# Weights lifted one state sooner, exponents ahead of gatherings, and a centring that waits for the mean alone

### What is the reference?

```python
def block(x):                      # x (4, 512, 128)
    x = x + layernorm(attn(layernorm(x)))
    x = x + layernorm(ffn(layernorm(x)))

def attn(x):                       # a Mamba block, D_INNER 256, 16 states
    h = layernorm(x) * g + b;  h = h + (h @ sq_w + sq_b)
    u, z = split(h @ in_proj_w);   u = silu(causal_conv(u))
    dt, Bm, Cm = split(u @ x_proj_w)
    delta = softplus(dt @ dt_w + dt_b);  A = -exp(A_log)
    for each t:  hst = exp(delta*A) * hst + delta*Bm*u;  y_t = sum_n hst*Cm
    y = (y + u*D) * silu(z) @ out_proj_w
    return x + res_scale * y * (y @ srw_w + srw_b)

def ffn(x):                        # fp4_linear: blocks of 16 of x and w are
    gate, up = fp4_linear(x, w_gate), fp4_linear(x, w_up)    # rounded to an
    return fp4_linear(silu(gate) * up, w_down)               # FP4 grid
```

### What was edited?

The absolute values of the weights' first two parts move on ScalarE from iterations 2 and 4 to 1 and 3; VectorE's lift of the first part moves from state 3 to state 2. On TensorE three groups of exponents move ahead: the one of iteration 2 ahead of the turning, those of 4 and 6 between the turning and the gathering. In the second layer norm ScalarE's centring, which reads the mean, waits for the operation that writes it instead of for the one behind it.

```diff
@@ ScalarE, in the loop over s
-                if s in (2, 4, 8):
-                    part = (2, 4, 8).index(s)
+                if s in (1, 3, 8):
+                    part = (1, 3, 8).index(s)
                     act.wait_ge(S["wx_ready"], part + 1)
                     act.wait_ge(S["start_ready"], 2 if part < 2 else 3)
                     if part > 0:
@@ ScalarE, after the loop
             for j in range(C):
-                act.wait_ge(S["mv4"], j + 1)
+                act.wait_ge(S["moments4"], j + 1)
                 nc.scalar.activation(zc[:, j], z1[:, j], ACT.Identity, bias=mv345[:, j, 1, 0:1],
                                      scale=-1.0).then_inc(S["zc_ready"], 1)
@@ TensorE, in the loop over s
                     gathered(s - 3)
+                if s == 2:
+                    pe.wait_ge(S["E_ready"], 8 + s)
+                    exponents(4 + s // 2)
                 if s <= NS:
                     turned_strip(s - 1)
+                if s in (4, 6):
+                    pe.wait_ge(S["E_ready"], 8 + s)
+                    exponents(4 + s // 2)
                 if s >= 3 and not ahead:
                     gathered(s - 3)
-                if s in (2, 4, 6):
-                    pe.wait_ge(S["E_ready"], 8 + s)
-                    exponents(4 + s // 2)
@@ VectorE, in the loop over states
-                if state in (3, 5, 9):
-                    part = (3, 5, 9).index(state)
+                if state in (2, 5, 9):
+                    part = (2, 5, 9).index(state)
                     dve.wait_ge(S["wM_ready"], part + 1)
@@ VectorE, moments
                 link(nc.vector.bn_stats(st345[:, j, k], rows))
-                link(nc.vector.bn_aggr(mv345[:, j, k], st345[:, j, k]))
+                nc.vector.bn_aggr(mv345[:, j, k], st345[:, j, k]).then_inc(S[f"moments{3 + k}"], 1)
+                dve.wait_ge(S[f"moments{3 + k}"], j + 1)
```

More of the change, by code:

```diff
@@ L169, in program @@
                  "yg_ready oT_ready oTe_ready oc_ready outsr_ready ot_ready y2s_ready y3_ready r_ready "
-                 "mv3 rs3 z1_ready x1_ready mv4 rs4 zc_ready am_ready rc_ready recip_ready xn_ready hfM_ready lift_ready "
+                 "moments3 moments4 mv3 rs3 z1_ready x1_ready mv4 rs4 zc_ready am_ready rc_ready recip_ready xn_ready hfM_ready lift_ready "
                  "low_ready sc_ready hfqT_ready hfT_ready g_ready th_ready up_ready ud_ready "
```

### Where does the old version spend its time?

One profiled execution on the slowest core, in us unless ns is written; L12 is line 12 of the kernel. 1 busy time (PEld: TensorE's weight loads), 2 busy tenths in 40 slices (PEclk: granted clock), 3 DMA queues, 4 the chain that ended last, 5 costly groups with the idle time before them and its releaser, 6 DMA issues.

```text
span 85.7 us, 1749 instructions; the slowest of 8 cores (84.2 to 85.7 us)
## 1 busy us (share of the span) xinstructions
PE 72.4 (84%) x621; PEld 59.4 (69%) x621; DVE 64.9 (76%) x148; ACT 51.7 (60%) x117; POOL 54.4 (63%) x71
## 2 busy tenths in 40 slices
PE   2993999999989989487599999899889997949830
PEld 2981888646767867375579989697589984639730
DVE  2338559779999799794999999999358765489920
ACT  0932276685879758997979887978730231406130
POOL 6137998000599999999999999960002697084050
PEclk9999999999999999999999999999999999999999
DMA  0968100000268465700000000000000000000002
GB/s 13 166 185 255 36 0 0 0 8 8 61 190 126 143 206 133 128 7 0 0 4 8 0 0 0 0 0 8 0 0 0 0 0 0 0 4 8 0 0 61
DMA packets 3805, 3.76 MB, mean 44 GB/s; under 512 B 506, under 2 KB 2772, under 8 KB 3796
## 3 DMA queue, kind: packets, MB, share of 16 engines
q1 hardware_dynamic: 3236, 3.17, 14.9%
q10 hardware_dynamic: 560, 0.48, 3.1%
HBM read 3.50 MB, written 0.15 MB: 43 GB/s over the span
## 4 chain that ended last, share of the span: by engine, by line
PE 49%; DVE 18%; ACT 12%; issue 6%; DMA 5%; POOL 5%; POOLq 1%; ACTq 1%; DVEq 0%
PE bank L510 24%; PE bank L594 6%; DMA xs<-in_x 5%; ACT bank L424 4%; DVE hs L905 4%; ACT E L416 4%; ACT hc L432 3%; PE bank L607 2%; PE bank L553 2%; PE bank L544 2%; PE bank L536 2%; POOL sc L349 2%; PE bank L736 2%; POOL rs L344 2%; PE bank L740 1%
## 5 line engine op out<-in xcount | busy, mean ns | idle before, releaser
L510 PE MATMUL bank<-ident 128*128 128x128 f32 x175 | 25.5, 291 | 4.7 <-ACT hc L432 3.1
L510 PEld LDWEIGHTS bank<-ident 128*128 128x128 f32 x175 | 21.1, 150 | 8.2 <-ACT hc L432 4.6
L905 DVE TENSOR_TENSOR_SCAN hs<-bank,h0T,dB 128x256 f32<-128x256 f32 x32 | 21.8, 733 | 0.8 <-ACT bank L424 0.5
L323 POOL TENSOR_TENSOR dB<-du,Bbc 128x512 f32<-128x512 f32 x16 | 20.5, 1297 | 0.0
L424 ACT ACTIVATE bank<-delta,negA 128x256 f32<-128x256 f32 x32 | 14.0, 476 | 3.6 <-DVE hs L905 3.6
L221 POOL TENSOR_TENSOR E<-E,duT 128x512 f32<-128x512 f32 x8 | 10.4, 1295 | 0.0
L416 ACT ACTIVATE E<-bank 128x512 f32<-128x512 f32 x16 | 9.0, 598 | 1.8 <-PE bank L594 1.8
L510 PE MATMUL bank<-ident,hs 128*128 128x128 f32 x64 | 9.7, 274 | 0.1
L510 PE MATMUL bank<-ident,hc 128*128 128x128 f32 x64 | 9.4, 274 | 0.0
L432 ACT ACTIVATE hc<-bank,Ct 128x256 f32<-128x256 f32 x21 | 8.8, 469 | 0.8 <-PE bank L510 0.8
L594 PE MATMUL bank<-diagA,rest 64*128 64x256 f32 x64 | 8.8, 399 | 0.3 <-ACT E L416 0.3
(11 more groups left out here) (156 smaller groups left out, 120.0 us busy)
## 6 DMA issues: line engine op xcount, KB each, us to landing
Bbc<-b_rows SPq DMA_DIRECT2D x7, 256.0 KB, 4.0
head<-in_head ACTq DMA_DIRECT2D x1, 320.0 KB, 5.6
Bbc<-b_rows SPq DMA_DIRECT2D x2, 128.0 KB, 3.6
wraw<-in_w_down SPq DMA_DIRECT2D x1, 176.0 KB, 5.2
xs<-in_x SPq DMA_DIRECT2D x1, 128.0 KB, 2.7
xs<-in_x ACTq DMA_DIRECT2D x1, 128.0 KB, 4.6
wraw<-in_w_gate SPq DMA_DIRECT2D x1, 128.0 KB, 4.8
wraw<-in_w_up SPq DMA_DIRECT2D x1, 128.0 KB, 4.7
```

What stands on the lines that cost most here:

```text
L323: nc.gpsimd.tensor_tensor(dB[:, state % HR], du1[:, :, :], row, ALU.mult).then_inc(S["dB_ready"], 1)
L510: return nc.tensor.matmul(out, src, ident[0:m, 0:m], start=start, stop=stop, is_transpose=True)
L905: nc.vector.tensor_tensor_scan(hs[:, state % HSR, dt], bank[DECAY[state % 2]][:, dt * W:(dt + 1) * W], dB[:, state % HR, dt], h0T[:, q, dt ...
```

### What were the times without the change?

| what | value |
|---|---|
| median of 3 runs | 87.5 us |
| the profiled execution | 87.53 us, span 85.7 us |
| spans of the cores | 84.2 to 85.7 us |
| PE busy | 72.4 us (84%) |
| VectorE busy | 64.9 us (76%) |
| GpSimd busy | 54.4 us (63%) |
| ScalarE busy | 51.7 us (60%) |
| granted TensorE clock | 0.991 to 1.0 |

### What happened to the run time?

Run time stayed within half a per cent, down by 0.31%.

The kernel after takes 87.16 us (median of 22 runs) against 87.47 us before (22 runs): the ratio is 0.9969, with a 95% interval of 0.9956 to 0.9982. So 0.31 us is won, where 0.5 us was forecast. A time here is the median of all executions of a kernel, while a ratio leaves out the disturbed ones (one of before stood at 95.91 us), so a ratio is not quite the quotient of the two times beside it.

The account below looks back on a forecast made before the run. GpSimd, gapless in the scan loop to 55.80 us, was taken to cap the loop, cutting TensorE's roughly 0.9 us to 0.37 us; with 0.1 us from the tail, 87.5 - 0.37 - 0.1 = 87.0 us, range 86.7 to 87.5.

Parts of the forecast that it names:

- Waits for hc and for absolute values end: Scan loop: absolute values taken sooner on ScalarE should end VectorE's waits of 0.64 and 1.26 us; TensorE stood 1.37 us twice.
- End states about 0.9 us sooner: Scan loop: TensorE reaches the end states at about 43.05 instead of 43.97 us, exponents ahead of gatherings saving 0.45 us each.
- Most of it is lost again at GpSimd's scaled weights: Scan loop: TensorE needs scaled weights at 52.82 us, GpSimd hands them over at 52.65, so about 0.13 us is left.
- 0.37 us left at the loop's end: Third part of the weights, ready at 55.86 us for a use at 56.27, cuts a gain of 0.46 to about 0.37 us.
- The centring brings 0.1 us: Second layer norm: the mean is there 0.19 us sooner, but the reciprocal's input step waits for GpSimd's power; about 0.1 us won.
- The rival, slower through GpSimd's products: Scan loop: absolute value ahead of block 10's exponential slips GpSimd about 0.2 us at two blocks; 87.9 us; slower: 0.10.

### Why was the prediction right in sign and range, and where its steps missed?

**The cause of the outcome.** The time fell by 0.31 us (87.16 against 87.47 us, ratio 0.9969) because the scan loop got 0.5 us shorter while the second layer norm got 0.2 us longer. Starts in the loop are counted here on core 4 from TensorE's first exponents, ahead of the loop; its end is read at yg, the first product behind it. The reordering in the loop makes all of the gain: with the centring put back the kernel took 87.02 us against 87.50 us, ratio 0.9943. The earlier centring makes the loss: alone on the kernel before it took 87.67 us against 87.50 us, ratio 1.0019 (1.0003 to 1.0035). 87.0 us was forecast, from 0.37 us won in the loop and 0.1 us behind it. The second term had the wrong sign, and the first was too small by 0.1 us, which made up for a part of it; that the time still came out only 0.16 us from the forecast is in part luck.

**Waits for hc and for absolute values end: right.** The prediction said that ScalarE, taking two absolute values sooner, would end VectorE's two waits (0.64 and 1.26 us) and shorten TensorE's for hc (1.37 us twice). In the kernel after VectorE's are gone, and TensorE's are 0.7 us each; a third one of 0.34 us is new, so TensorE stood 1.73 us for hc instead of 2.74 us.

**End states about 0.9 us sooner: mis-sized.** TensorE's end states of the third quarter were forecast at 43.05 instead of 43.97 us, with the earlier absolute values and the exponents ahead of gatherings (0.45 us each) both counted; measured, the start moved from 22.73 to 22.05 us, 0.68 us. The two savings don't add up: the absolute values and the lift alone brought the start to 22.04 us, the exponents alone to 22.18 us. Either of them already ends ScalarE's wait of 0.45 us for exponents, and in the kernel after ScalarE goes without a wait from 31.68 to 42.79 us while TensorE waits for its hc. So by the trace ScalarE's own work sets the pace there; no run made that work shorter to confirm it. VectorE now waits 0.70 us for these end states, which it did not before, so this is what sets its start into the second half of the loop.

**Most of it is lost again at GpSimd's scaled weights: right as a mechanism.** TensorE's second turning of weights moved by only 0.08 us (31.58 to 31.50), close to the 0.13 us forecast, and it starts 0.06 us behind the end of GpSimd's scaling (51.24 + 0.83 = 52.07, start 52.13). Either half of the reordering alone, the lift or the exponents, brought the yg product 0.49 us forward, as much as both. With GpSimd's work kept but its hand-over removed, and the centring put back, the turning moved to 30.96 us, and yg came at 39.94 us instead of 40.10 us with only the centring put back: 0.16 us of the 0.68 us is shown to be lost there.

**0.37 us left at the loop's end: too little; 0.5 us was measured.** The step that failed took the 0.37 us left to TensorE at the third part of the weights as the gain of the whole loop. TensorE did get about that: it starts on them 0.32 us sooner (56.27 - 21.24 = 35.03 before, 55.34 - 20.63 = 34.71 after). But the chain that ends the loop there is VectorE's. Its scans of states 13 and 14 start 34.26 us after the first exponents before (55.50 - 21.24) and 33.57 us after the change, 0.69 us sooner; TensorE's late turning of state 13 then costs VectorE 0.17 us only, and TensorE's last turning waits for the last scan in either kernel. So 0.5 us came through.

**The centring brings 0.1 us: wrong in sign, it costs 0.2 us.** Centring on the mean alone was to bring forward VectorE's block maxima, and with them its next step, the input of the reciprocal, until that step met GpSimd's power (its operation of 0.7 us that takes the roots of the variances). Two errors stand here. The first is one of size. The reciprocal's input step needs GpSimd's power too, and the time of that hand-over was taken as nothing: in the kernel after the step starts 0.11 us behind the power's end (67.34 + 0.70 = 68.04, start 68.15), and before the change it started 0.15 us behind it (69.13, start 69.28), held by the maxima, so only 0.04 us is there to win. The second is the missed cost. With the block maxima done ahead of the power, GpSimd goes straight on from the power to its scales, which start 0.10 us ahead of the input step and run beside it; before the change the step started 0.07 us ahead of them. The step takes 0.30 instead of 0.18 us and the two products behind it 0.60 instead of 0.50 us; ScalarE's absolute values follow late by as much. With GpSimd's scales held back until that step was done, it took 0.17 us and the products 0.49 us, and the kernel 86.89 us against 87.50 us, ratio 0.9934.

The Trainium skill, page "SBUF — State Buffer", section "Who interferes with whom", says that a VectorE instruction with two SBUF inputs contends with a GpSimd instruction that reads SBUF. The input step reads the maxima and the power from SBUF, and the trace agrees that it grows, by 0.12 us. The same section calls what the two share an exclusive lock; here a scale of 0.72 us began 0.10 us ahead of the step, and the step was done 0.40 us after the scale's start, so the measured cost is far under a whole instruction.

**The rival, slower through GpSimd's products: did not happen.** It supposed that the absolute value ahead of the exponential of block 10 would hold up GpSimd by 0.2 us at two blocks. GpSimd's last driving term starts 34.62 us after the first exponents in the kernel after (55.25 - 20.63) and 34.56 us before; it has not slipped by more than 0.06 us.

What stays open: VectorE's two products of centred values and reciprocals (hx) took 0.60 us in the kernels with the earlier centring and unheld scales, and 0.49 us with held scales, which run beside them as well. In the kernel after, GpSimd's second scale starts just when the first product does (68.75 and 68.77 us), and it is the second product that grew, to 0.37 from 0.29 us; with held scales the first scale was under way and the second started behind both products. Which phase of the scales it is that lengthens the products was not tried apart.

### What carries over to other kernels?

When an engine in a loop has no gap, as GpSimd here all through the scan loop, count for every gain elsewhere where that engine's next hand-over stands. And when two reorderings shorten the same wait, replay them together and look for the engine that runs out of gaps: here they brought the end states 0.69 and 0.55 us forward alone and 0.68 us together, and either left ScalarE without a wait ahead of them. Then follow the chain that ends last behind that hand-over; the engine that met the wait need not be the one that sets the end. In a short serial stage, an earlier input that is not the last one to arrive wins nothing, and it can start a neighbour's work beside the critical step. Ask what else the earlier event lets go.

### What did the runs show of the hardware that was not expected?

A VectorE step on 16 elements of each of 128 partitions took 0.17 us with GpSimd idle, 0.18 us when a GpSimd instruction started 0.07 us behind its start, and 0.30 us when one had started 0.1 us ahead of it. GpSimd's two scales themselves took 1.41 us when they started behind the end of that step, and 1.51 and 1.52 us when they started 0.07 us behind and 0.1 us ahead of its start. It was the second scale that grew, to 0.81 and 0.82 us from 0.71 us, where it ran beside the second of the two VectorE products told next. Two VectorE products of 128 x 128 together took 0.49 us beside scales that had started 0.22 us ahead of them, 0.50 us with 0.43 us, and 0.60 us beside scales that had started 0.72 us ahead of them, so the phase between the two engines matters and not only whether they overlap.
